# Summing the convolution taps of later groups in fp32r, with a stationary of full width, in an S4D and LoRA feed-forward kernel

## The chip, the cores and the metric

The kernel runs on one core of one Trainium2 chip. The metric is the device time of one execution in microseconds (us); for the kernel before it is the median of three runs. The profile is one further execution, recorded by the hardware profiler, with a time of its own.

## What is computed

The reference, cut to what matters. The input `x` is 128 batches by 64 channels (H) by 1024 positions (L); each channel is convolved with a kernel that is a sum over 64 complex states, masked by a length, and the result goes through a linear layer with a routed low-rank part.

```python
# S4D, per channel h
dtA = A * dt[:, None]
K = 2.0 * einsum('hn,hnl->hl', Cs, exp(dtA[:, :, None] * arange(L))).real   # N = 64 states summed
y = irfft(rfft(u_m, 2L) * rfft(K, 2L))[..., :L] + u_m * D[:, None]
y = y * mask
# feed-forward over the last axis
base = xf @ W_base.T + b_base
w = softmax of the top 2 of xf @ W_router.T, spread over 8 experts
lora = einsum('ter,te,eor->to', xf @ A.T, w, B) * 2
x = x + base + lora
```

## The kernel before

**Tiling.** The work goes by channel i = 0..63; one channel is a matrix of 128 batches (rows) by 1024 positions, in 8 chunks of 128. A "head" in the code is the loop body for one channel. Four heads (j = 0 to 3) are unrolled, and a group of four is one turn of the hardware loop: group 0 and the last group are written out, 14 turns lie between them. All five engines run their own instruction stream (`block.sync` and so on) in the order written; they meet only by semaphores.

**Convolution.** Within a chunk the convolution is a product with a 128 x 128 Toeplitz matrix of the first 128 taps (`toep`, `conv`, L963); what comes from earlier chunks goes through a state of 64 complex numbers: `input_product` (L953) projects each chunk on the states, a recurrence of VectorE and ScalarE (`state_step` L739 and L747, `cross_terms` L514 and L515) carries it from chunk to chunk, and L970 reads it out. Then VectorE masks (L752), and the masked `ym` goes through the linear layer, 1160 columns in three segments of 388, 388 and 384 (`linear`, L977), and the low-rank product (`lora`, L989: columns 248, 388, 388). In each head the next channel's convolution and the input product of the one after it stand in the middle of the linear layer.

**Number format.** Each product but a few is made of three fp32r matmuls: both operands are split into a high part (a copy to fp32r, by ScalarE) and a low part (the difference, by VectorE or GpSimd), and high*high, high*low and low*high are summed in PSUM. The transposes (L945, L984) and the sum of the taps are the plain fp32 ones.

**Tables and taps of a group.** Four channels at a time, tables of powers are made: angles on VectorE in head j = 0 (`angle_step`), Sin and Exp on ScalarE, then `powers` (L250, L251) and `tables` (L265 to L277) on GpSimd at the end of its head j = 0. They stand in `comb`, 128 partitions (2 channels by 64 states) by 2 parts (real, imaginary) by 2 pairs. The real part of `comb` from column FCOL on, once L268 has added the skip, holds each state's part of the taps; `taps_ready` says so. The taps are the sum over the 64 states, hence over partitions, and TensorE makes it: `sum_k` (L993 to L996) multiplies by `parity`, a stationary of two columns, ones in rows 0 to 63 of the first and in rows 64 to 127 of the second, and writes two rows by 256 columns of the PSUM tile `ps_h` (`k_bank`). VectorE splits that in high and low (`split_k`, L714 and L716), SyncE stores it to DRAM (`store_k`) and loads it back as Toeplitz matrices (`load_toep`).

**Order of work around it.** The order is written out by hand, in `head` of each engine. TensorE calls `sum_k(t + 1)` in head j = 1, after it has waited for `hwt_lo_ready` and ahead of `lora(2)` (L1074 to L1077), so 15 times in a run; the taps of group 0 are summed once at the start, into another bank (L1020). ScalarE in head j = 1 does the late states, then `weight` (L604), the high parts of y (L536), `hwt_hi` (L611) and the early states of a later channel. VectorE does the late states, `u_lo` (L726), `g_lo`, the routing (L764 to L778), masks, the low part of y's first half (L289), `hwt_lo` (L784), a state step, `split_k`, a state step, and the sums with x (L793).

```python
            def sum_k(g, sums=k_bank):
                pe.wait_ge(taps_ready, g + 1)
                pe.matmul(sums, parity[:], comb[:, 0, :, FCOL:FCOL + P], start=True,
                          stop=True).then_inc(k_summed, 1)
```

Of the kernel before, what the change touches and what calls it, by code (L numbers as in the profile page):

```python
# [7 lines left out]
F32 = mybir.dt.float32  # L8
F32R = mybir.dt.float32r
I32 = mybir.dt.int32  # L10
AX_X = mybir.AxisListType.X
ALU = mybir.AluOpType
ACT = mybir.ActivationFunctionType

P = 128
# [11 lines left out]
def s4d_lora_ffn(nc, x, xt, lengths, prm, skip, w_all, b_base, b2, out):  # L27
# [21 lines left out]
    GP = UNROLL // 2  # L49
    NPOS = P + 1  # L50

    LAM_RE, FCOL, LAM_IM = P, NPOS, 2 * NPOS
# [16 lines left out]
    with ExitStack() as ctx:  # L69
        def sb(name, shape, dt=F32):  # L70
            return ctx.enter_context(nc.sbuf_tensor(name, shape, dt))

        def sem(name):
            return ctx.enter_context(nc.semaphore(name))
# [13 lines left out]
        half_pi = sb("half_pi", [P, 1])  # L88
        preloaded = sb("preloaded", [P, 2])
        pos = sb("pos", [P, NPOS])  # L90
        parity = sb("parity", [P, 2])
        signs = sb("signs", [P, 2, GP])

        coef = sb("coef", [P, 6, HP])
# [38 lines left out]
        comb = sb("comb", [P, 2, GP, TROW])  # L133
# [16 lines left out]
        def bank(name):  # L150
            return ctx.enter_context(nc.psum_tensor(name, [P, BANK], F32))
# [2 lines left out]
        ps_y = [bank(f"ps_y{s}") for s in range(2)]  # L154
        ps_u = [bank(f"ps_u{s}") for s in range(2)]
        ps_h = bank("ps_h")
        k_bank = ps_h[0:2, P:P + GP * P]
        k_bank0 = ps_base[1][0:2, 0:GP * P]

# [11 lines left out]
        const_ready = sem("const_ready")  # L171
# [16 lines left out]
        sincos_ready = sem("sincos_ready")  # L188
        powers_ready = sem("powers_ready")
        taps_ready = sem("taps_ready")  # L190
        early_tab = sem("early_tab")
        tab_chain = sem("tab_chain")
        comb_ready = sem("comb_ready")
        tab_stored = sem("tab_stored")
        k_summed = sem("k_summed")
# [42 lines left out]
        def i_left(i, ahead):  # L238
            return not isinstance(i, int) or i + ahead < H
# [4 lines left out]
        def powers(engine, g):  # L244

            if not isinstance(g, int) or g > 0:
                engine.wait_ge(tab_stored, 64 * g)
                engine.wait_ge(k_summed, g)
            engine.wait_ge(sincos_ready, 3 * g + 3)
            engine.tensor_tensor(comb[:, 1, :, 0:NPOS], decay[:], sines[:], ALU.mult).then_inc(powers_ready, 1)  # L250
            engine.tensor_tensor(comb[:, 0, :, 0:NPOS], decay[:], cosines[:], ALU.mult).then_inc(powers_ready, 1)  # L251
            engine.wait_ge(powers_ready, 2 * g + 2)
# [33 lines left out]
        def low_y(engine, i, j, half):  # L286
            engine.wait_ge(y_hi_ready, 2 * i + half + 1)
            c = slice(half * HALF, (half + 1) * HALF)
            engine.tensor_tensor(y_lo[:, j % 2, c, :], ym[:, c, :], y_hi[:, j % 2, c, :].bitcast(F32),  # L289
                                 ALU.subtract).then_inc(y_lo_ready[half], 1)  # L290
# [182 lines left out]
        def _(act):  # L473
# [4 lines left out]
            def preload(function):  # L478
                c = 0 if function == ACT.Sin else 1
                act.activation(preloaded[:, c:c + 1], half_pi[:], function)  # L480

            def group_decay(g):
                act.wait_ge(decay_arg, g + 1)
                act.activation(decay[:], decay[:], ACT.Exp).then_inc(sincos_ready, 1)

            def group_sincos(g):
                act.wait_ge(angle_ready, 2 * g + 1)
                act.activation(sines[:], theta[:], ACT.Sin).then_inc(sincos_ready, 1)
                act.wait_ge(angle_ready, 2 * g + 2)
                act.activation(cosines[:], turns[:], ACT.Sin, scale=-1.0, bias=half_pi[:]).then_inc(sincos_ready, 1)  # L490

            def split_u(i, j, loads):
                act.wait_ge(xt_loaded[j % 2], loads)
                act.activation(u_hi[:, j % 2, :, :], xt_slot[:, j % 2, :, :], ACT.Copy).then_inc(u_hi_ready, 1)  # L494

            def split_g(i):
                act.wait_ge(g_turned, i + 1)
                act.activation(g_hi[:], ps_h[:, 0:P], ACT.Copy).then_inc(gf_hi_ready, 1)

            def split_f(j):  # L500
                act.activation(f_hi[:, j % 2, :], tab[:, j % UNROLL, FCOL + 1:FCOL + NPOS],
                               ACT.Copy).then_inc(gf_hi_ready, 1)
# [14 lines left out]
            def split_state(i, half):  # L517
                a, b = (0, HALF - 1) if half == 0 else (HALF - 1, NV)
                act.wait_ge(state_chain, STATE_STEPS * i + 2 * (b - 1))
                act.activation(s_hi[:, a:b, :], state[:, a:b, :], ACT.Copy).then_inc(s_hi_ready, 1)  # L520

            def early_states(i, j):
                first_state(i)
                for c in (1, 2):
                    cross_terms(i, j, c)
                split_state(i, 0)

            def late_states(i, j):
                for c in range(3, NV):
                    cross_terms(i, j, c)  # L530
                split_state(i, 1)
# [43 lines left out]
                    split_f(0)  # L575
            split_state(0, 1)
            preload(ACT.Exp)
            split_u(1, 1, 16)
            for u in range(HALF, HALF + 2):
                weight_high(u)  # L580
# [15 lines left out]
            def head(i, j, t=None):  # L596
                if i_left(i, 1):
                    late_states(i + 1, j + 1)
                if j == 0 and t is not None:
                    preload(ACT.Sin)  # L600
                    group_sincos(t + 1)
                    preload(ACT.Exp)
                act.wait_ge(below_ready, i + 1)
                act.activation(weight[:], below[:], ACT.Exp).then_inc(weight_ready, 1)  # L604
                if j == 0 and t is not None:
                    group_decay(t + 1)
                if i_left(i, 1):
                    split_y(i + 1, j + 1, 0)
                    split_y(i + 1, j + 1, 1)
                act.wait_ge(hw_turned, i + 1)  # L610
                act.activation(hwt_hi[:], ps_h[:, 0:P], ACT.Copy).then_inc(hwt_hi_ready, 1)  # L611
                if i_left(i, 2):
                    early_states(i + 2, j + 2)
                if i_left(i, 3):
                    loads = 16 * (H // 2) if t is None else 32 * t + 32 + 16 * ((j + 1) // 2)
                    if t is None:
                        loads = 16 * ((i + 3) // 2 + 1)
                    split_u(i + 3, j + 3, loads)
                    turned = 16 * (H // UNROLL) if t is None else 16 * t + 16 + 16 * ((j + 3) // UNROLL)
                    act.wait_ge(tab_loaded[(j + 3) % UNROLL], turned)  # L620
                    split_g(i + 3)
                    split_f(j + 3)
# [10 lines left out]
        def _(dve):  # L633
# [148 lines left out]
            def split_hw(i):  # L782
                dve.wait_ge(hwt_hi_ready, i + 1)
                dve.tensor_tensor(hwt_lo[:], ps_h[:, 0:P], hwt_hi[:].bitcast(F32),  # L784
                                  ALU.subtract).then_inc(hwt_lo_ready, 1)
# [115 lines left out]
            def head(i, j, t=None):  # L901
                g = None if t is None or j != 0 else t + 1
                if i_left(i, 1):
                    for c in range(3, NV):
                        state_step(i + 1, j + 1, c, g)
                if g is not None:
                    angle_step(g, 8)
                if isinstance(i, int) and i == 0:
                    dve.wait_ge(b2_hi_ready, 1)
                    dve.scalar_tensor_tensor(out=b2_lo[:], in0=b2_words[:], scalar=SCALING, in1=b2_hi[:].bitcast(F32),  # L910
                                             op0=ALU.mult, op1=ALU.subtract).then_inc(b2_lo_ready, 1)
                if i_left(i, 2):
                    split_u(i + 2, j + 2)
                    split_g(i + 2)
                route(i)
                if i_left(i, 1):
                    mask_y(i + 1, 0)
                    mask_y(i + 1, 1)
                    low_y(dve, i + 1, j + 1, 0)
                split_hw(i)  # L920
                if i_left(i, 2):
                    state_step(i + 2, j + 2, 1)
                    if j == 1 and t is not None:
                        split_k(t + 1)
                    state_step(i + 2, j + 2, 2)
                sum_out(i, j, 0)
                sum_out(i, j, 1)
                sum_out(i, j, 2)
# [10 lines left out]
        def _(pe):  # L939
# [50 lines left out]
                                   skip_group_check=True)  # L990
                mm.then_inc(lora_done, 1)

            def sum_k(g, sums=k_bank):  # L993
                pe.wait_ge(taps_ready, g + 1)
                pe.matmul(sums, parity[:], comb[:, 0, :, FCOL:FCOL + P], start=True,  # L995
                          stop=True).then_inc(k_summed, 1)  # L996

            def keep_warm(times):

# [17 lines left out]
            keep_warm(WARM)  # L1017
            turn_g(0, 0, 16)
            input_product(0, 0)
            sum_k(0, k_bank0)  # L1020
            keep_warm(WARM)
            pe.wait_ge(k_ready, 2)
            pe.wait_ge(toep_loaded[0], 16)
# [118 lines left out]
```

## Time and profile before

| what | value |
|---|---|
| median of three runs | 1226.51 us (1226.42, 1226.51, 1227.13) |
| time of the profiled execution | 1228.58 us |
| its span | 1226.8 us |
| TensorE matmul (PE) busy | 1198.6 us, 98% |
| weight loads (PEld) busy | 1145.4 us, 93% |
| VectorE (DVE) busy | 787.8 us, 64% |
| ScalarE (ACT) busy | 641.8 us, 52% |
| GpSimd (POOL) busy | 538.4 us, 44% |
| mean granted TensorE clock | 0.987 of full speed |

The span runs from the first recorded instruction to the last; the execution's own time is 1.8 us longer. Busy time of PE includes matmuls that overlap in the array, so the distance from one start to the next, and not the duration of a record, is what a matmul costs in a row of them. The fp32 matmul of the code shows as two instructions in the trace, an fp32r one as one.

### The profile page before, as it was taken

How to read it: one execution, taken by the hardware profiler on the slowest of the kernel's cores; microseconds unless marked ns; L12 is line 12 of the kernel's file. 1: busy time of each engine (PE TensorE's matmuls, PEld its weight loads, DVE VectorE, ACT ScalarE, POOL GpSimd, SP SyncE). 2: the span in 40 equal slices, each digit the busy share in tenths (PEclk: the TensorE clock that was granted, in tenths of full speed). 3: DMA queues.
4: the chain of work that ended last, by engine and by line, in shares of the span. 5: the costliest groups of instructions: out<-in, count | busy, mean ns of one | idle time of the engine just before them, and what ended most of it. 6: DMA issues, size and time to landing. Idle time of an engine off the chain costs nothing.

```text
span 1226.8 us, 22550 instructions
## 1 busy us (share of the span) xinstructions
PE 1198.6 (98%) x6568; PEld 1145.4 (93%) x6568; DVE 787.8 (64%) x2386; ACT 641.8 (52%) x1540; POOL 538.4 (44%) x517
## 2 busy tenths in 40 slices
PE   5799999999999999999999999999999999999998
PEld 4689999999999999999999999999999999999998
DVE  7866666566576666666566576666666566666563
ACT  5654645555464554655455464654655455464450
POOL 1363633535344453633535354453634535354331
PEclk7899999999999999999999999999999999999999
DMA  7323333424324323333423323333332423323310
GB/s 253 124 80 119 113 92 116 133 73 127 121 72 126 120 87 111 115 95 106 133 81 120 120 78 119 120 94 103 119 98 100 134 86 114 120 87 110 121 39 35
DMA packets 65861, 132.27 MB, mean 108 GB/s; under 512 B 6576, under 2 KB 40112, under 8 KB 65840
## 3 DMA queue, kind: packets, MB, share of 16 engines
q1 hardware_dynamic: 65840, 132.01, 33.6%
q8 instruction: 10, 0.16, 0.1%
q14 instruction: 11, 0.09, 0.0%
HBM read 89.82 MB, written 42.17 MB: 108 GB/s over the span
## 4 chain that ended last, share of the span: by engine, by line
PE 95%; DVE 2%; ACT 1%; DMA 1%; issue 0%; SPq 0%; DVEq 0%
PE ps_base L977 65%; PE ps_base L989 8%; PE ps_y L963 7%; PE ps_u L953 6%; PE ps_y L970 6%; PE ps_base L1011 1%; PE ps_h L995 1%; DMA w_words<-in_w_all_dram 1%; PE ps_h L984 1%; PE ps_h L945 1%; DVE w_lo L721 0%; DVE u_lo L726 0%; DVE state L747 0%; ACT ps_y L515 0%; ACT ps_y L514 0%
## 5 line engine op out<-in xcount | busy, mean ns | idle before, releaser
L977 PE MATMUL ps_base<-w_hi,y_hi 128*128 128x384 f32 x1512 | 522.7, 346 | 0.0
L977 PE MATMUL ps_base<-w_lo,y_hi 128*128 128x384 f32 x1512 | 512.4, 339 | 0.0
L977 PE MATMUL ps_base<-w_hi,y_lo 128*128 128x384 f32 x1512 | 511.6, 338 | 0.0
L283 POOL TENSOR_TENSOR s_lo<-state,s_hi 128x512 fp32r<-128x512 f32 x127 | 163.9, 1290 | 291.1 <-ACT s_hi L520 289.1
L977 PEld LDWEIGHTS ps_base<-w_hi,y_hi 128*128 128x128 f32 x1512 | 283.8, 188 | 4.6
L977 PEld LDWEIGHTS ps_base<-w_lo,y_hi 128*128 128x128 f32 x1512 | 284.6, 188 | 0.1
L977 PEld LDWEIGHTS ps_base<-w_hi,y_lo 128*128 128x128 f32 x1512 | 283.9, 188 | 0.0
L289 POOL TENSOR_TENSOR y_lo<-ym,y_hi 128x512 fp32r<-128x512 f32 x63 | 81.6, 1296 | 321.0 <-ACT y_hi L536 321.0
L747 DVE TENSOR_TENSOR state<-state,ps_y 128x128 f32<-128x128 f32 x384 | 110.2, 287 | 145.2 <-ACT ps_y L515 143.2
L514 ACT ACTIVATE ps_y<-state,tab 64x128 f32<-64x128 f32 x384 | 139.7, 364 | 104.2 <-DVE state L747 100.4
L536 ACT ACTIVATE y_hi<-ym 128x512 fp32r<-128x512 f32 x128 | 78.8, 633 | 147.6 <-DVE ym L752 147.6
L432 POOL TENSOR_TENSOR slots<-slots,bias_rows 128x1024 f32<-128x1024 f32 x64 | 155.3, 2426 | 0.0
L515 ACT ACTIVATE ps_y<-state,tab 64x128 f32<-64x128 f32 x384 | 142.2, 370 | 4.9
L739 DVE SCALAR_TENSOR_TENSOR state<-state,tab,ps_u 128x128 f32<-128x128 f32 x384 | 132.3, 344 | 8.7
L793 DVE TENSOR_TENSOR slots<-ps_base,slots 128x388 f32<-128x388 f32 (+1 forms) x192 | 96.2, 509 | 59.4 <-PE ps_base L989 58.5
L520 ACT ACTIVATE s_hi<-state 128x384 fp32r<-128x384 f32 (+1 forms) x128 | 74.2, 580 | 71.1 <-DVE state L747 71.1
L963 PE MATMUL ps_y<-u_hi,toep 128*128 128x512 f32 x256 | 101.7, 397 | 7.4 <-ACT s_hi L520 7.4
L604 ACT ACTIVATE weight<-below 128x8 f32<-128x8 f32 x64 | 13.1, 205 | 175.7 <-DVE below L766 175.7
L764 DVE COPY logit<-ps_base 128x8 f32<-128x8 f32 x64 | 10.6, 165 | 129.4 <-PE ps_base L977 129.4
L726 DVE TENSOR_TENSOR u_lo<-xt_slot,u_hi 128x1024 fp32r<-128x1024 f32 x64 | 84.7, 1324 | 0.0
L752 DVE TENSOR_TENSOR ym<-ps_y,mask_cols 128x512 f32<-128x512 f32 x128 | 81.7, 679 | 0.0
L494 ACT ACTIVATE u_hi<-xt_slot 128x1024 fp32r<-128x1024 f32 x64 | 66.8, 1044 | 2.5 <-DMA xt_slot<-in_xt_dram 2.5
(145 smaller groups left out, 1611.0 us busy)
## 6 DMA issues: line engine op xcount, KB each, us to landing
xt_slot<-in_xt_dram SPq DMA_DIRECT2D x64, 512.0 KB, 3.8
slots<-in_x_dram SPq DMA_DIRECT2D x64, 512.0 KB, 3.4
out_dram<-slots SPq DMA_DIRECT2D x63, 512.0 KB, 2.9
tab_dram<-comb SPq DMA_DIRECT2D x64, 129.5 KB, 2.5
toep<-k_dram SPq DMA_DIRECT2D x64, 128.0 KB, 3.2
tab<-tab_dram SPq DMA_DIRECT2D x63, 129.5 KB, 3.1
w_words<-in_w_all_dram SPq DMA_DIRECT2D x8, 580.0 KB, 9.6
b_words<-in_b_dram SPq DMA_DIRECT2D x1, 512.0 KB, 13.8
```

The costliest lines, as they stand in the source:

```text
L283: engine.tensor_tensor(s_lo[:, a:b, :], state[:, a:b, :], s_hi[:, a:b, :].bitcast(F32), ALU.subtract).then_inc(s_lo_ready, 1)
L432: pool.tensor_tensor(x_slot(j), x_slot(j), bias_rows[:], ALU.add).then_inc(x_biased, 1)
L514: act.activation(cross[0:N, :], state[N:P, c - 1, :], ACT.Copy, scale=lam[N:P])
L515: act.activation(cross[N:P, :], state[0:N, c - 1, :], ACT.Copy, scale=lam[0:N]).then_inc(cross_ready, 1)
L726: dve.tensor_tensor(u_lo[:, j % 2, :, :], xt_slot[:, j % 2, :, :], u_hi[:, j % 2, :, :].bitcast(F32), ALU.subtract).then_inc(u_lo_ready, 1)
L739: dve.scalar_tensor_tensor(out=state[:, c, :], in0=state[:, c - 1, :], scalar=tab[:, j % UNROLL, LAM_RE:LAM_RE + 1], in1=v_chunk(c), op0=A ...
L747: dve.tensor_tensor(state[:, c, :], state[:, c, :], cross, ALU.add).then_inc(state_chain, 1)
L752: dve.tensor_tensor(ym[:, c, :], ps_y[half][:].rearrange(chunked, c=HALF), mask_cols[:, c, :], ALU.mult).then_inc(y_masked, 1)
L793: dve.tensor_tensor(x_slot(j)[:, a:b], ps_base[s][:, 0:b - a], x_slot(j)[:, a:b], ALU.add).then_inc(out_ready[s], 1)
L963: pe.matmul(ps_y[half][:], toep[:, j % UNROLL, part, :], u[:, j % 2, c, :], start=(n == 0), stop=False)
L977: mm = pe.matmul(ps_base[s][:, 0:SEG[s + 1] - SEG[s]], y[:, j % 2, c, :], w[:, c, SEG[s]:SEG[s + 1]], start=(c == 0 and n == 0), stop=(c = ...
L989: mm = pe.matmul(ps_base[s][:, 0:b - a], h[:], w[:, a:b], start=False, stop=(n == 2), skip_group_check=True)
```

## The change

The first group's sum stays a plain fp32 matmul with two columns of `parity`. For the other 15 groups ScalarE rounds the taps to fp32r (`taps_hi`), VectorE takes the difference (`taps_lo`), and TensorE sums both with a 128 x 128 `parity_r`, whose other 126 columns are zero, into all 128 rows of `ps_h`. ScalarE's copy comes after its late states in head j = 1, VectorE's difference after the first half of `y_lo` and ahead of `split_hw`. GpSimd waits for `taps_lo` of the last group before it overwrites `comb`. `parity` grows from 2 to 128 columns, and its memset with it; ScalarE copies it to `parity_r` once at the start. The diff, cut to its core:

```diff
-        parity = sb("parity", [P, 2])
+        parity = sb("parity", [P, P])
+        parity_r = sb("parity_r", [P, P], F32R)
+        taps_hi = sb("taps_hi", [P, GP, P], F32R)
+        taps_lo = sb("taps_lo", [P, GP, P], F32R)
...
+        k_sums = ps_h[:, P:P + GP * P]
         k_bank = ps_h[0:2, P:P + GP * P]
...
             if not isinstance(g, int) or g > 0:
                 engine.wait_ge(tab_stored, 64 * g)
+                if not isinstance(g, int) or g > 1:
+                    engine.wait_ge(taps_lo_ready, g - 1)
                 engine.wait_ge(k_summed, g)
...
+            def split_taps(g):
+                act.wait_ge(taps_ready, g + 1)
+                if not isinstance(g, int) or g > 1:
+                    act.wait_ge(k_summed, g)
+                act.activation(taps_hi[:], comb[:, 0, :, FCOL:FCOL + P], ACT.Copy).then_inc(taps_hi_ready, 1)
...
             preload(ACT.Exp)
+            act.wait_ge(const_ready, 7)
+            act.activation(parity_r[:], parity[:], ACT.Copy).then_inc(parity_ready, 1)
             split_u(1, 1, 16)
...
+                if j == 1 and t is not None:
+                    split_taps(t + 1)
                 act.wait_ge(below_ready, i + 1)
...
                     low_y(dve, i + 1, j + 1, 0)
+                if j == 1 and t is not None:
+                    dve.wait_ge(taps_hi_ready, t + 1)
+                    dve.tensor_tensor(taps_lo[:], comb[:, 0, :, FCOL:FCOL + P], taps_hi[:].bitcast(F32),
+                                      ALU.subtract).then_inc(taps_lo_ready, 1)
                 split_hw(i)
...
-            def sum_k(g, sums=k_bank):
-                pe.wait_ge(taps_ready, g + 1)
-                pe.matmul(sums, parity[:], comb[:, 0, :, FCOL:FCOL + P], start=True,
-                          stop=True).then_inc(k_summed, 1)
+            def sum_k(g):
+                pe.wait_ge(taps_lo_ready, g)
+                pe.wait_ge(parity_ready, 1)
+                pe.matmul(k_sums, parity_r[:], taps_hi[:], start=True, stop=False)
+                pe.matmul(k_sums, parity_r[:], taps_lo[:], start=False, stop=True).then_inc(k_summed, 1)
...
-            sum_k(0, k_bank0)
+            pe.wait_ge(taps_ready, 1)
+            pe.matmul(k_bank0, parity[:, 0:2], comb[:, 0, :, FCOL:FCOL + P], start=True, stop=True).then_inc(k_summed, 1)
```

## Rows read from the trace of the kernel before

**Rows 1.** The page: busy times, granted clock by slice, the chain by line.
```profile
PE 1198.6 (98%) x6568; PEld 1145.4 (93%) x6568; DVE 787.8 (64%) x2386; ACT 641.8 (52%) x1540; POOL 538.4 (44%) x517
...
PEclk7899999999999999999999999999999999999999
...
PE ps_base L977 65%; PE ps_base L989 8%; PE ps_y L963 7%; PE ps_u L953 6%; PE ps_y L970 6%; PE ps_base L1011 1%; PE ps_h L995 1%; DMA w_words<-in_w_all_dram 1%; PE ps_h L984 1%; PE ps_h L945 1%; DVE w_lo L721 0%; DVE u_lo L726 0%; DVE state L747 0%; ACT ps_y L515 0%; ACT ps_y L514 0%
```

**Rows 2.** Windows, all engines: stretch, length, busy time (instructions) per engine, clock, DMA.
```profile
67.00:70.00 3.00, 3.00 (x10) 3.00 (x11) 1.87 (x6) 2.13 (x6) 3.00 (x2) 0.50 0.00 0
...
90.25:1000.00 909.75, 909.75 (x5030) 871.94 (x5029) 583.20 (x1766) 484.80 (x1175) 416.49 (x392) 1.00 0.34 108
```

**Rows 3.** The chain that ended last, around one tap sum: start, length, what.
```profile
160.67 0.52 PE ps_h L995 x2
161.19 1.07 PE ps_base L989 x6
```

**Rows 4.** The same view in a head without a tap sum.
```profile
106.10 0.88 PE ps_base L989 x6
```

**Rows 5.** Timeline of TensorE around that tap sum: start, duration, instruction.
```profile
160.33 0.34 PE L977 MATMUL ps_base<-w_hi,y_lo 128*128 128x388 f32 x1
160.60 0.59 PE L995 MATMUL ps_h<-comb,parity 128*2 128x256 f32 x2
161.12 0.38 PE L989 MATMUL ps_base<-b_hi,hwt_hi 128*128 128x248 f32 x1
161.34 0.28 PE L989 MATMUL ps_base<-b_lo,hwt_hi 128*128 128x248 f32 x1
```

**Rows 6.** Timeline of TensorE in a head without a tap sum.
```profile
123.96 0.34 PE L977 MATMUL ps_base<-w_hi,y_lo 128*128 128x388 f32 x1
124.13 0.28 PE L989 MATMUL ps_base<-b_hi,hwt_hi 128*128 128x248 f32 x1
124.25 0.27 PE L989 MATMUL ps_base<-b_lo,hwt_hi 128*128 128x248 f32 x1
```

**Rows 7.** The instructions of L995 after the start: duration min/median/max in ns.
```profile
L995 PEld LDWEIGHTS ps_h<-comb,parity x30: 80/82/83, 87.1 to 1115.7; 128*2 128x2 f32 x30
L995 PE MATMUL ps_h<-comb,parity x30: 377/377/378, 87.1 to 1115.9; 128*2 128x256 f32 x30
```

**Rows 8.** Timeline of weight loads: the first behind the tap sum at 87 us.
```profile
87.66 0.19 PEld L989 LDWEIGHTS ps_base<-b_hi,hwt_hi 128*128 128x128 f32 x1 [0.44 <-issue]
```

**Rows 9.** ScalarE: timeline in a head j = 1, and the durations of L488.
```profile
150.01 0.63 ACT L520 ACTIVATE s_hi<-state 128x512 fp32r<-128x512 f32 x1 [0.35 <-DVE state L747]
154.11 0.21 ACT L604 ACTIVATE weight<-below 128x8 f32<-128x8 f32 x1 [3.46 <-DVE below L766]
...
L488 ACT ACTIVATE sines<-theta x16: 402/404/405, 13.8 to 1089.4; 128x258 f32<-128x258 f32 x16
```

**Rows 10.** VectorE: timeline in the same head, and the durations of L250 and L726.
```profile
157.65 0.69 DVE L289 TENSOR_TENSOR y_lo<-ym,y_hi 128x512 fp32r<-128x512 f32 x1
158.90 0.29 DVE L784 TENSOR_TENSOR hwt_lo<-ps_h,hwt_hi 128x128 fp32r<-128x128 f32 x1 [0.55 <-ACT hwt_hi L611]
...
L250 DVE TENSOR_TENSOR comb<-decay,sines x1: 429/429/429, 14.6 to 14.6; 128x258 f32<-128x258 f32 x1
...
L726 DVE TENSOR_TENSOR u_lo<-xt_slot,u_hi x64: 1211/1218/2309, 12.3 to 1178.8; 128x1024 fp32r<-128x1024 f32 x64
```

**Rows 11.** GpSimd's timeline: the instruction that makes the taps ready.
```profile
148.28 0.19 POOL L268 TENSOR_TENSOR comb<-comb,cur 128x2 f32<-128x2 f32 x1
```

**Rows 12.** The start: timelines of GpSimd, ScalarE and VectorE.
```profile
1.15 0.20 POOL L412 MEMSET ident<- 128x128 f32 x1
...
34.02 1.04 ACT L494 ACTIVATE u_hi<-xt_slot 128x1024 fp32r<-128x1024 f32 x1
...
38.62 1.23 ACT L536 ACTIVATE y_hi<-ym 128x512 fp32r<-128x512 f32 x2 [1.43 <-DVE ym L752]
...
36.77 1.21 DVE L726 TENSOR_TENSOR u_lo<-xt_slot,u_hi 128x1024 fp32r<-128x1024 f32 x1
```

More of the change, by code:

```diff
@@ L190, in s4d_lora_ffn @@
         taps_ready = sem("taps_ready")
+        parity_ready = sem("parity_ready")
+        taps_hi_ready = sem("taps_hi_ready")
+        taps_lo_ready = sem("taps_lo_ready")
         early_tab = sem("early_tab")
```

## The prediction, made before the changed kernel was run

> **What bounds the kernel now.** I read the page first, then the windows, the chain that ended last, and the timelines of each engine around one tap sum. The page gives TensorE 98% of the span, and 95% of the chain is its; the tap sum (L995) is 1% of that chain [rows 1]. The windows show what kind of bound this is: from 90.25 to 1000 us the engine is busy for the whole 909.75 us at a granted clock of 1.00, while VectorE, ScalarE and GpSimd each have a third or more free [rows 2]. So in the loop nothing is waited for; the matmul stream is the time, and a microsecond taken out of it is a microsecond of the whole, as long as no other engine becomes late by that. The granted clock is at its upper level (2.4 GHz) in every slice after the first three [rows 1], and stays there through the tap sums, so there is no clock to win back.
>
> **What the tap sum costs on TensorE.** Records of matmuls overlap, so I count from start to start. In the chain, the pair of L995 takes 0.52 us and the six L989 behind it 1.07 [rows 3]; in a head without a tap sum the same six take 0.88 [rows 4]. So one sum costs 0.52 + 1.07 - 0.88 = 0.71 us. The timeline says the same another way: from the last L977 to the second L989 there are 161.34 - 160.33 = 1.01 us with the sum [rows 5] and 124.25 - 123.96 = 0.29 without it [rows 6]: 0.72. It also shows three parts. The pair starts 0.27 us after the last L977, where the normal step of that 388-column matmul is 0.17 (0.10 late); the two instructions take 160.60 to 161.12, 0.52; and the first L989 takes 0.22 to the next one where 0.12 is normal (0.10). The two edges are moments at which the stream doesn't run on: behind the sum the load unit had been idle for 0.44 us when it began the weights of the next matmul [rows 8], which were thus not loaded ahead. All 30 instructions of the 15 sums after the start lie at 377 to 378 ns [rows 7], so I take 0.715 for each.
>
> **What replaces it.** Two fp32r matmuls of 256 columns with a 128-column stationary. The nearest row is L989 with 248 columns, which has the same kind of operands and steps by 0.12 [rows 6]; the 388 columns of L977 step by 0.17, which is 0.44 ns a column [rows 6]. Between the two rows, 256 columns cost 0.118, two of them 0.235. I expect no edges, since everything around is then of one kind, as between L977 and L989 in rows 6. Saved: 0.715 - 0.235 = 0.48 us a group, times 15 = 7.2 us. From below, the edges could stay: 0.715 - 0.235 - 0.20 = 0.28, times 15 = 4.2. From above, 256 columns at 0.44 ns and nothing besides are 0.113 a matmul: 0.715 - 0.225 = 0.49, times 15 = 7.4. I take the value from the L989 rows, which are nearest in size and kind.
>
> **The weight loads.** A load of two columns took 82 ns [rows 7], one of 128 columns 0.19 us [rows 8]. If the wider loads stood in the open, the pair would pay 2 x 0.11 us more, and the saving would be 0.26 a group, 3.9 us in all, and the time 1222.6. But L989 loads for 0.19 us and yet steps by 0.12, so its loads run beside the stream [rows 6, 8], and I take nothing. The Trainium skill (TensorE: Matmul & The Clock Gate, LDWEIGHTS) prices a load by its columns alone, so that the old stationary is almost free and the new one costs 107 ns a time: a rule that speaks against this change. By it, with both loads in the open, the estimate would be 1219.3 + 30 x 0.107 = 1222.5 us; the trace agrees with the difference (0.19 against 0.082 us) but shows it hidden.
>
> **The added steps.** *ScalarE, taps_hi.* 128 x 256 elements; Sin over 258 columns took 0.404 us [rows 9], so 0.41. It comes after the late states: ScalarE is free from 150.64 until `below` releases it at 154.11, idle 3.46 [rows 9]. The taps are ready at 148.28 + 0.19 = 148.47 [rows 11], 2.2 us before ScalarE asks. Cost on the path: nothing; if that cover were gone, `weight` and with it the gates, hw and the low-rank product would be later by it. Its second wait, for the last group's sum, was met a whole group, some 73 us, before (14 groups from 87.1 to 1115.7 [rows 7]). *VectorE, taps_lo.* A tensor_tensor over 258 columns took 0.429 us [rows 10]. It stands between y_lo (to 158.34) and hwt_lo, ahead of which VectorE is idle for 0.55 [rows 10]: covered, with 0.12 to spare. Beside GpSimd such an instruction can be slower, at worst 2309 against 1218 ns [rows 10], which makes 0.81 and hwt_lo 0.26 late. Behind it are queued hwt_lo, a state step and split_k; TensorE asks for hwt_lo at 160.33 + 0.17 = 160.50, and it was there at 159.19, so 1.3 us of cover are left even for that. *TensorE's new wait* for taps_lo adds nothing: taps_lo is ahead of hwt_lo on VectorE, and hwt_lo is waited for just before. *GpSimd's added wait* is met three heads earlier. No DMA is added or moved. split_k gets its sum about 0.3 us earlier: it ended at 160.60 + 0.59 = 161.19 [rows 5], and the second new matmul would start at 160.50 + 0.12 = 160.62 and end 0.28 later like a 248-column one [rows 6], at 160.90. So VectorE's later work moves along with TensorE.
>
> **The start.** parity's memset grows to the size of ident's, 0.20 us [rows 12], so TensorE's first warming matmul begins up to 0.2 us later; nothing on the path hangs on it. parity_r is a ScalarE copy of 128 x 128, about 0.3 us, ahead of u_hi at 34.02. u_hi would end at 35.4 in place of 35.06; VectorE asks for it at 36.77, and ScalarE idles 1.43 us before y_hi at 38.62 [rows 12]. Nothing. What I can't exclude is that the moments at which the clock is granted shift in the first 70 us: a stretch of 3 us such as 67 to 70 ran at 0.50 [rows 2], the level of 1.2 GHz, and would take 1.5 us less or more at the other level. So 1.5 us each way.
>
> **Sum.** Against the profiled execution: 1228.58 - 7.2 = 1221.4 us (span 1226.8 - 7.2 = 1219.6). That execution lies 2.07 us above the median of the runs; the same saving from 1226.51 gives **1219.3 us**. A measurement of this kernel can tell about 0.2%, 2.45 us, from no change, so "faster" begins below 1224.06.
>
> **The rivals.** *The edges or the loads stay.* For it: the edges may come from the change of bank, from the semaphore or from the width of the stationary and not from fp32; against it: L989 with its own wait and bank has no edge in rows 6. It gives 4.2 us and 1222.3 (3.9 and 1222.6 with the loads in the open instead). *Only streamed columns count.* The pair took 0.52 us, 4.6 times the 0.113 of 256 columns at the pace of L977. If the true price is four times, 0.45, and what the trace shows beyond it is a fixed price of any sum put in between, the new pair of twice 0.113 saves only 0.225 a group, 3.4 us: 1223.1. For it: 4.6 is near 4; against it: the edges, as above. The Trainium skill (FP8 and Floating Point Precision, TensorE Precision Notes) states the rule behind it, that true fp32 makes four passes through the array; by that rule the trace agrees on the pair and has its edges over and above. *The gain is given back.* TensorE is 0.48 us earlier once per four heads, and another engine could be late there: VectorE's chain of split_k, state step and the sums with x is the nearest. For it: these sums start with no idle time. Against it: that chain is released by the tap sum itself and moves with it, and TensorE has a whole segment of work before it needs the bank. With all of it given back the time is 1226.5. *Slower.* VectorE runs strictly in order, so if taps_hi is not there when it arrives, hwt_lo is late and TensorE stands before the low-rank product. The first 1.3 us are slack and the next 0.48 only eat the gain: it decides from hwt_lo 1.8 us late on, that is from a taps_hi that is ready after 160.3 in place of 151.1 (158.90 + 1.8, less the 0.43 of taps_lo). Each further microsecond costs 15 us; at 2.3 us late the time would be 1226.5 + 15 x 0.5 = 1234. Against it: 7 us of margin for taps_hi before VectorE arrives, in rows 9 and 10. *The change does not do what it says*: a matmul in fp32r that still shows as two instructions of half the rate would cost 4 x 0.118 = 0.47 against the 0.52, and beside the edges' 0.2 only 0.05 would be won, 3.7 us and 1222.8; the L989 rows, same format, speak against it.
>
> **Chances.** The forecast 0.77; edges or loads stay 0.07; only columns count 0.04; format as before 0.02; given back 0.06; slower 0.04. The first four are faster by over 0.2%, 0.90 together, of which I give 0.01 to same for the clock of the start: faster 0.89, same 0.07, slower 0.04. The range is 1219.3 less 1.5 for the clock of the start, and up to 1222.9 to take in the partial gains: 1217.8 to 1222.9.
>
> **What would show it.** In the profile after: two matmuls of 128 x 256 on ps_h per group, with 128-column loads, from the last L977 to the second L989 0.53 us and not 1.01; no edge; hwt_lo at most 0.3 us later against hw; TensorE without idle time in the loop at a clock of 1.00; a group's period 0.48 us shorter. The prediction is wrong if the period shrinks by less than 0.3, if TensorE waits for VectorE before L989, or if the first 71 us have moved by more than 1.5.

## The result, and the profile after

The changed kernel takes 1217.35 us (median of four runs, 1217.1 to 1217.54) against 1226.53 for the kernel before (1226.42 to 1227.13): ratio 0.9924, 95% interval 0.9911 to 0.9936. That is 9.18 us less, where 7.2 were forecast, and 0.45 us below the range. The page of the changed kernel, where L1000, L1012, L1019 and L1020 are what L977, L989 and L995 were:

```profile
PE 1187.7 (98%) x6568; PEld 1144.5 (94%) x6568; DVE 793.8 (65%) x2401; ACT 646.4 (53%) x1556; POOL 541.4 (45%) x517
...
PEclk8799999999999999999999999999999999999999
...
PE ps_base L1000 66%; PE ps_base L1012 7%; PE ps_y L986 7%; PE ps_y L993 6%; PE ps_u L976 6%; DVE w_lo L740 1%; DMA w_words<-in_w_all_dram 1%; PE ps_h L1007 1%; PE ps_h L968 1%; DVE u_lo L745 0%; DVE state L766 0%; ACT ps_y L530 0%; DVE small L669 0%; ACT ps_y L529 0%; ACT y_hi L551 0%
```

The tap sum has left the chain's list, and so has L1011, a matmul of the start; the rest is within one point of rows 1. TensorE is still the bound, with no idle time in the loop and a clock of 1.00, as the windows show (stretch, length, busy time of each engine, clock, DMA):

```profile
67.00:70.00 3.00, 3.00 (x20) 2.96 (x19) 1.93 (x6) 2.14 (x5) 3.00 (x3) 1.00 0.00 0
90.25:1000.00 909.75, 909.75 (x5072) 879.77 (x5071) 592.89 (x1795) 492.70 (x1196) 423.25 (x395) 1.00 0.34 108
```

TensorE's timeline around the group's tap sum, to be read against rows 5:

```profile
157.94 0.33 PE L1000 MATMUL ps_base<-w_hi,y_lo 128*128 128x388 f32 x1
158.12 0.28 PE L1019 MATMUL ps_h<-taps_hi,parity_r 128*128 128x256 f32 x1
158.23 0.28 PE L1020 MATMUL ps_h<-taps_lo,parity_r 128*128 128x256 f32 x1
158.35 0.28 PE L1012 MATMUL ps_base<-b_hi,hwt_hi 128*128 128x248 f32 x1
158.46 0.28 PE L1012 MATMUL ps_base<-b_lo,hwt_hi 128*128 128x248 f32 x1
```

From the last linear matmul to the second low-rank one there are 158.46 - 157.94 = 0.52 us, and not 1.01: the sum costs 0.52 - 0.29 = 0.23 us, the edges are gone, and 0.49 us a group are saved where it stands. VectorE's timeline in the same head shows the added taps_lo (L941) in the idle time of before; 0.34 us of idle time are left ahead of hwt_lo:

```profile
155.14 0.69 DVE L298 TENSOR_TENSOR y_lo<-ym,y_hi 128x512 fp32r<-128x512 f32 x1
155.75 0.42 DVE L941 TENSOR_TENSOR taps_lo<-comb,taps_hi 128x256 fp32r<-128x256 f32 x1
156.50 0.29 DVE L803 TENSOR_TENSOR hwt_lo<-ps_h,hwt_hi 128x128 fp32r<-128x128 f32 x1 [0.34 <-ACT hwt_hi L630]
```

But the loop got shorter by more than that. The first and the last tap sum of the later groups, 14 groups apart:

```profile
85.27 0.28 PE L1019 MATMUL ps_h<-taps_hi,parity_r 128*128 128x256 f32 x1
...
1105.12 0.28 PE L1019 MATMUL ps_h<-taps_hi,parity_r 128*128 128x256 f32 x1
```

That is (1105.12 - 85.27) / 14 = 72.85 us a group. Before it was (1115.7 - 87.1) / 14 = 73.47 [rows 7]. So 0.62 us are gone from each group, 0.49 at the tap sum and 0.13 elsewhere. Laid side by side from one tap sum to the next, the two timelines drift apart by about 0.01 us at a time; nowhere is there a wait that has gone. A stretch of linear matmuls behind the first turn of the tables, from its first matmul to the next convolution, before:

```profile
163.71 0.42 PE L977 MATMUL ps_base<-w_hi,y_hi 128*128 128x384 f32 x1
...
172.27 0.39 PE L963 MATMUL ps_y<-u_hi,toep 128*128 128x512 f32 x1
```

and the same one after:

```profile
160.86 0.42 PE L1000 MATMUL ps_base<-w_hi,y_hi 128*128 128x384 f32 x1
...
169.39 0.39 PE L986 MATMUL ps_y<-u_hi,toep 128*128 128x512 f32 x1
```

8.56 us have become 8.53. **The experiments had to find what sets this pace.** Theory A: the addresses of the operands in SBUF, since the change's tensors push all that are allocated behind `parity` up by 3040 bytes a partition (a tensor takes a multiple of 32 bytes: `parity` grows from 32 to 512, and `parity_r`, `taps_hi` and `taps_lo` add 512, 1024 and 1024). Theory B: the spread part hangs on the sum itself or on the added work.

One thing had to be set aside. The profiled execution of before came to its first tap sum at 87.14 us, the one after at 85.27. That is not the change: in the runs below, kernels with the change came there between 84.35 (e4) and 87.10 (e3), and those without it between 85.02 and 86.67. One of them, e7, with the period of before, came there at 85.25 and took 1226.48 us in that execution. The stretch from 67 to 70 us ran at 0.50 of the clock in the one [rows 2] and at 1.00 in the other. So 1.89 of the 2.07 us by which the profiled execution of before lay above the median of its runs are this start (87.14 against 85.25 in e7).

### The profile page after: what moved, and what is told of

The parts are those of the page before. It is cut to its first block, busy times and chain, and to the rows that moved or that the text cites. A ratio compares the mean times of both kernels' runs of the same rounds, so it can differ in the third digit from the quotient of the medians.

```text
span 1215.7 us, 22609 instructions
## 1 busy us (share of the span) xinstructions
PE 1187.7 (98%) x6568; PEld 1144.5 (94%) x6568; DVE 793.8 (65%) x2401; ACT 646.4 (53%) x1556; POOL 541.4 (45%) x517
## 4 chain that ended last, share of the span: by engine, by line
PE 94%; DVE 3%; ACT 1%; DMA 1%; issue 0%; SPq 0%; DVEq 0%
PE ps_base L1000 66%; PE ps_base L1012 7%; PE ps_y L986 7%; PE ps_y L993 6%; PE ps_u L976 6%; DVE w_lo L740 1%; DMA w_words<-in_w_all_dram 1%; PE ps_h L1007 1%; PE ps_h L968 1%; DVE u_lo L745 0%; DVE state L766 0%; ACT ps_y L530 0%; DVE small L669 0%; ACT ps_y L529 0%; ACT y_hi L551 0%
## 5 line engine op out<-in xcount | busy, mean ns | idle before, releaser
L1000 PE MATMUL ps_base<-w_hi,y_hi 128*128 128x384 f32 x1512 | 521.7, 345 | 0.0
L1000 PE MATMUL ps_base<-w_lo,y_hi 128*128 128x384 f32 x1512 | 511.9, 339 | 0.0
L1000 PE MATMUL ps_base<-w_hi,y_lo 128*128 128x384 f32 x1512 | 511.3, 338 | 0.0
L1000 PEld LDWEIGHTS ps_base<-w_hi,y_hi 128*128 128x128 f32 x1512 | 284.0, 188 | 4.6
L1000 PEld LDWEIGHTS ps_base<-w_lo,y_hi 128*128 128x128 f32 x1512 | 284.2, 188 | 0.0
L1000 PEld LDWEIGHTS ps_base<-w_hi,y_lo 128*128 128x128 f32 x1512 | 284.2, 188 | 0.0
L298 POOL TENSOR_TENSOR y_lo<-ym,y_hi 128x512 fp32r<-128x512 f32 x63 | 84.8, 1347 | 315.9 <-ACT y_hi L551 315.9
```

Of the source, the lines that this page charges most:

```text
L1000: mm = pe.matmul(ps_base[s][:, 0:SEG[s + 1] - SEG[s]], y[:, j % 2, c, :], w[:, c, SEG[s]:SEG[s + 1]], start=(c == 0 and n == 0), stop=(c = ...
```

## The experiments

All were timed in five rounds beside the kernel before. The period is the distance of the first and the last L995 (or its successor) of the later groups by 14, from TensorE's timeline of the run's profile; the local cost is from the last linear matmul ahead of the sum to the second low-rank matmul, less the 0.29 us of rows 6.

| run | what | period, us | median, us (before beside it) |
|---|---|---|---|
| before | | 73.47 | 1226.53 |
| change | | 72.85 | 1217.35 (1226.53) |
| e1_layout | before, the change's addresses | 73.31 | 1224.56 (1226.81) |
| e2_late | change, before's addresses | 72.96 | 1218.92 (1226.81) |
| e3_narrow_r | change, 2-column fp32r | 72.81 | 1217.12 (1226.81) |
| e4_wide_f32 | change, 128-column fp32 | 73.04 | 1220.23 (1226.81) |
| e5_old_sum | change, old sum | 73.31 | 1224.13 (1226.56) |
| e6_shift32 | before, 32 bytes | 73.41 | 1225.66 (1226.56) |
| e7_shift3072 | before, 3072 bytes | 73.46 | 1226.58 (1226.56) |
| e8_high_only | change, one matmul | 72.73 | 1215.64 (1226.56) |
| e9_shift480 | before, 480 bytes | 73.31 | 1224.46 (1226.80) |
| e10_shift192 | before, 192 bytes | 73.28 | 1223.64 (1226.80) |
| e11_from_y | before, 3040 bytes ahead of y_hi | 73.21 | 1222.90 (1226.80) |
| e12_placed | change, placed like e11 | 72.75 | 1216.01 (1226.57) |

**Addresses alone, and the change without them.** e1 adds to the kernel before only room:

```diff
-        parity = sb("parity", [P, 2])
+        parity_room = sb("parity_room", [P, P])
+        parity = parity_room[:, 0:2]
+        spare_r = sb("spare_r", [P, P], F32R)
+        spare_hi = sb("spare_hi", [P, GP, P], F32R)
+        spare_lo = sb("spare_lo", [P, GP, P], F32R)
```

> The kernel before, with the change's tensors only allocated (parity 128 columns wide, three unused ones behind it), so that every later tensor stands at the address it has in the changed kernel. The changed kernel's loop period is 0.62 us shorter, of which 0.49 is seen at the tap sum and 0.13 is spread over the other matmuls. Theory A (the addresses of the operands set the pace of the stream): period 73.47 - 0.13 = 73.34 us, time about 1226.5 - 2 = 1224.5. Theory B (the spread part hangs on the sum or on the added work): period 73.47, time 1226.5.

It ran at 73.31 us a group and 1224.56 us in all, ratio 0.9983 (0.9974 to 0.9992): 2.25 us less than the kernel before (1226.81), with the same instructions. The first and the last sum in its timeline:

```profile
85.16 0.59 PE L999 MATMUL ps_h<-comb,parity_room 128*2 128x256 f32 x2
...
1111.45 0.59 PE L999 MATMUL ps_h<-comb,parity_room 128*2 128x256 f32 x2
```

e2 is the converse: in the changed kernel, `parity`, `parity_r`, `taps_hi` and `taps_lo` are allocated behind all other tensors.

```diff
-        parity = sb("parity", [P, P])
...
+        parity_old = sb("parity_old", [P, 2])
...
+        parity = sb("parity", [P, P])
...
         zeros = ym[0:H, 0:2, :]
```

> The changed kernel with its new tensors allocated behind all others, so that the old ones keep the addresses they had before. Theory A (addresses): period 72.84 + 0.13 = 72.97 us, time about 1219.3. Theory B: as the change, period 72.84 and 1217.4.

It ran at 72.96 and 1218.92 us (0.9938, 0.9924 to 0.9951). Both are theory A's values; B falls. At the addresses of before the new sum saves 73.47 - 72.96 = 0.51 us a group and 7.9 us in all, near to the 0.48 and 7.2 of the forecast. The placement gives the rest: e3 below, at the change's addresses and as fast as the change, ran in the same rounds as e2 and took 1217.12.

**What makes fp32 dear here.** Two runs take the two properties of the old sum apart, with the splits and the addresses of the change.

```diff
-                pe.matmul(k_sums, parity_r[:], taps_hi[:], start=True, stop=False)
-                pe.matmul(k_sums, parity_r[:], taps_lo[:], start=False, stop=True).then_inc(k_summed, 1)
+                pe.matmul(k_bank, parity_r[:, 0:2], taps_hi[:], start=True, stop=False)
+                pe.matmul(k_bank, parity_r[:, 0:2], taps_lo[:], start=False, stop=True).then_inc(k_summed, 1)
```

> The change with a stationary of two columns, in fp32r. If fp32 makes both the pair's price and the edges, this is as fast as the change, 1217.4 us, with 0.52 us from the last linear matmul to the second low-rank one. If the width of the stationary makes the edges (0.20 us a group), 15 x 0.20 = 3 us come back: 1220.4.

Two columns in fp32r are as fast as 128: period 72.81 against 72.85. TensorE and its weight loads around the sum (PEld is the load):

```profile
86.93 0.33 PE L1000 MATMUL ps_base<-w_hi,y_lo 128*128 128x388 f32 x1
87.10 0.28 PE L1019 MATMUL ps_h<-taps_hi,parity_r 128*2 128x256 f32 x1
87.22 0.28 PE L1020 MATMUL ps_h<-taps_lo,parity_r 128*2 128x256 f32 x1
87.34 0.27 PE L1012 MATMUL ps_base<-b_hi,hwt_hi 128*128 128x248 f32 x1
87.45 0.28 PE L1012 MATMUL ps_base<-b_lo,hwt_hi 128*128 128x248 f32 x1
```

```profile
86.93 0.08 PEld L1019 LDWEIGHTS ps_h<-taps_hi,parity_r 128*2 128x2 f32 x1
87.11 0.08 PEld L1020 LDWEIGHTS ps_h<-taps_lo,parity_r 128*2 128x2 f32 x1
87.22 0.19 PEld L1012 LDWEIGHTS ps_base<-b_hi,hwt_hi 128*128 128x128 f32 x1
```

The loads of 0.08 and of 0.19 us both begin while the matmul ahead still runs, and the step is 0.12 with either. So the full width of the new stationary neither costs nor saves anything in fp32r. (With the width, the number of PSUM rows written changes too, here and in e4 against e5; no run parts the two.)

```diff
-                pe.matmul(k_sums, parity_r[:], taps_hi[:], start=True, stop=False)
-                pe.matmul(k_sums, parity_r[:], taps_lo[:], start=False, stop=True).then_inc(k_summed, 1)
+                pe.matmul(k_sums, parity[:], comb[:, 0, :, FCOL:FCOL + P], start=True, stop=True).then_inc(k_summed, 1)
```

> The change with the sum in plain fp32 and a stationary of 128 columns; the splits are still made and not used. If fp32 makes price and edges: as the kernel before, 1.01 us from the last linear matmul to the second low-rank one and 1226.5 us (1224.5 where the spread 0.13 us a group comes from elsewhere). If the narrow stationary makes the edges: 0.81 us and 1221 to 1223.

Plain fp32 with 128 columns ran at 73.04 and 1220.23 us, with 0.72 us from the last linear matmul to the second low-rank one. It came out on the side of the second branch and beyond it: 0.81 and 1221 to 1223 had been named. Its timeline:

```profile
84.17 0.33 PE L1000 MATMUL ps_base<-w_hi,y_lo 128*128 128x388 f32 x1
84.35 0.59 PE L1019 MATMUL ps_h<-comb,parity 128*128 128x256 f32 x2
84.59 0.46 PE L1012 MATMUL ps_base<-b_hi,hwt_hi 128*128 128x248 f32 x1
84.89 0.28 PE L1012 MATMUL ps_base<-b_lo,hwt_hi 128*128 128x248 f32 x1
```

and its weight loads:

```profile
84.18 0.36 PEld L1019 LDWEIGHTS ps_h<-comb,parity 128*128 128x128 f32 x2
84.57 0.19 PEld L1012 LDWEIGHTS ps_base<-b_hi,hwt_hi 128*128 128x128 f32 x1
```

The pair starts 0.18 us after the last linear matmul, with its first load (84.18) ahead of it: no edge in front. Behind it the first L1012 still takes 0.30 us to the next, where 0.12 is normal, but the pair itself takes only 0.24 from start to start, and not 0.52. So only the whole can be priced: 84.89 - 84.17 - 0.29 = 0.43 us. The old sum in the same kernel is the other half of the comparison; it differs from e4 by `k_bank` and `parity[:, 0:2]` in the same call.

> The changed kernel with all its added steps (parity_r, taps_hi, taps_lo, their waits, its addresses), but the sum as before: plain fp32 with a stationary of two columns. The added steps cost nothing by the prediction, and the addresses give 0.16 us a group (the allocation alone ran at a period of 73.31): period 73.31 us, 1224.5 us, 1.01 us from the last linear matmul to the second low-rank one. If the added steps cost or the spread gain came from them, the period is off 73.31 by that. Against the run with 128 columns in fp32 (0.72 us in that place, period 73.04) it shows what the narrow stationary costs in fp32: 0.28 us a group.

It ran at 73.31 and 1224.13 us:

```profile
84.80 0.33 PE L1000 MATMUL ps_base<-w_hi,y_lo 128*128 128x388 f32 x1
85.07 0.59 PE L1019 MATMUL ps_h<-comb,parity 128*2 128x256 f32 x2
85.59 0.39 PE L1012 MATMUL ps_base<-b_hi,hwt_hi 128*128 128x248 f32 x1
85.81 0.28 PE L1012 MATMUL ps_base<-b_lo,hwt_hi 128*128 128x248 f32 x1
```

and its weight loads:

```profile
85.07 0.09 PEld L1019 LDWEIGHTS ps_h<-comb,parity 128*2 128x2 f32 x2 [0.25 <-issue]
85.59 0.19 PEld L1012 LDWEIGHTS ps_base<-b_hi,hwt_hi 128*128 128x128 f32 x1 [0.44 <-issue]
```

1.01 us again, so 0.72 for the sum, and neither the narrow weights nor the ones behind them are loaded ahead: each load starts with its matmul. This settles two things. The added steps on ScalarE, VectorE and GpSimd cost nothing: e5 has them all and its period is that of e1, which has none. And the 0.72 us of the old sum are 0.43 for plain fp32 and 0.29 (0.27 by the periods) for a narrow stationary **in** plain fp32; a narrow one in fp32r has no such price (e3). The Trainium skill (FP8 and Floating Point Precision, TensorE Precision Notes) states that true fp32 makes four passes. Four times the 0.113 us of 256 columns at the pace of L977 is 0.45, and 0.43 in e4 agrees with that. The rival that took all beyond four passes for a fixed price of any sum has fallen: with 128 columns in fp32 nothing is left beyond them, and with fp32r the two matmuls cost 0.23. Against e5, at the same addresses, the change saves 73.31 - 72.85 = 0.46 us a group, so the forecast's 0.48 lies between this and the 0.51 at the addresses of before.

**Does each matmul count?** e8 drops the L1020 matmul, so the low part of the taps is left out of the sum.

> The change without the second matmul, so the taps of the later groups are summed from their high parts alone (the low part of the sum is left out). If each matmul of 256 columns is paid in full by the whole, as the prediction has it: 0.118 us a group less, period 72.73, 15 x 0.118 = 1.8 us less than the change: 1215.6. If something else has become the bound: as the change.

Period 72.73, 0.12 less, and 1215.64 us, 1.7 less than the change. The stream is still the bound to the last matmul.

**Which address?** e6, e7, e9 and e10 put `spare`, an unused tensor of 32, 3072, 480 or 192 bytes a partition, ahead of `signs` in the kernel before; e11 puts 3040 bytes ahead of `y_hi` in place of that.

```diff
+        spare = sb("spare", [P, 120])
         signs = sb("signs", [P, 2, GP])
```

> The kernel before with 32 unused bytes a partition ahead of the tensors behind parity. The change moves them by 3040 bytes, which is an odd multiple of 32. If the fine alignment (32 against 64 bytes) sets the pace: period 73.31 us and 1224.5, as with the whole shift. If the coarse place does: 73.47 and 1226.5.

> The kernel before with 3072 unused bytes a partition in the same place: nearly the change's shift of 3040, but a multiple of 64 (and of 512). Fine alignment: 73.47 us and 1226.5, as before. Coarse place: 73.31 and 1224.5.

3072 bytes changed nothing (1.0001, 0.9992 to 1.0010), though they are within 32 bytes of the change's own 3040; so the coarse place is out. 32 bytes gave 73.41, between the two: the odd multiple of 32 is not the whole of it either. The ratio's interval holds 1 (0.9992, 0.9983 to 1.0001), but the period is told apart: e1, e5 and e9 agree on theirs to 0.01 us, and so do e7 and the kernel before.

> The kernel before with 480 unused bytes a partition where 3040 gave a period of 73.31 us, 32 gave 73.41, and 0 and 3072 gave 73.47. 480 is 3040 less 5 x 512. If the pace hangs on the address within 512 bytes: 73.31 us and 1224.5. If it hangs on more than that: another value.

> The kernel before with 192 unused bytes a partition, a multiple of 64 that puts the operands of the linear layer at multiples of 512 bytes. If only the odd multiple of 32 helps: 73.47 us and 1226.5. If the place within 512 matters otherwise, another period than 73.47; no theory of mine says which way.

480 bytes gave the period of 3040, 73.31, and 3072 that of 0: shifts that are equal within 512 bytes behave alike, in both pairs tried. Both pairs are equal within 128 and within 256 bytes as well, so the runs do not tell which of these distances it is. But 192 bytes, a multiple of 64, gave 73.28 and 1223.64 us, so alignment to 64 bytes is not what counts.

> The kernel before with 3040 unused bytes put ahead of y_hi, so that y_hi, y_lo and all behind them move as in the change, and x, xt, u and ym stay. If the stationaries of the linear layer (y_hi, y_lo) or the tables set the pace: 73.31 us and 1224.5. If the tensors ahead (x and xt, written by DMA, and u) do: 73.47 and 1226.5.

With only y_hi and what lies behind it moved, the period is 73.21 and the time 1222.90 us (0.9969, 0.9958 to 0.9980), better than with everything moved. So the gain comes from y_hi or tensors behind it, and my fixed choice of "73.31 or 73.47" missed: moving x, xt, u and ym along costs 0.10 a group.

The traces show where the time goes. Added up from start to start over the 14 groups, the steps of the linear layer (L977 and its successors) take 51.64 us a group in the kernel before and 51.65 in e7, but 51.50 in e1 and in e9: 0.14 of the 0.16 us. In e11 they take 51.46, and the convolution with the state's readout (L963, L970) 10.39 where before and e1 have 10.45 and 10.44. The pair of the tap sum takes 0.52 in all of them. Of what the linear layer reads, the streamed w_hi and w_lo are allocated ahead of `parity` and stand still in every run; only the stationaries y_hi and y_lo move.

**Both together.** e12 is the change with its new tensors and 480 unused bytes ahead of y_hi, and `signs` to `ym` where they were before.

> The change with the better placement of the last runs: x, xt, u and ym at the addresses of before, the new tensors and 480 unused bytes ahead of y_hi, so that y_hi and all behind it are shifted by 3552 bytes, the same place within 512 as in the run that moved them alone. If placement and the cheaper sum add up: period 72.96 (the change with the old addresses) - (73.47 - 73.21) = 72.71 us, and 1218.9 - 15 x 0.25 = 1215.1 us, below the change's 1217.4. If placement depends on more than the place within 512 bytes: between that and 1218.9.

It ran at 72.75 us a group and 1216.01 us (1215.85 to 1217.19), ratio 0.9914 (0.9900 to 0.9927), below the kernel before and by 1.3 us below the change's median. It was not run beside the change, and the intervals of the two ratios overlap; the period, 0.09 us shorter, is the firmer sign. It came within 0.04 us a group and 0.9 us in all of what adding up had promised.

## Why the prediction was wrong, point by point

**The bound: right.** No rival took the forecast's place: no gain was given back, no engine became late, and every partial gain would have been a smaller one. What is taken off TensorE comes off the whole: e8 drops one matmul and is 0.12 us a group shorter.

**The price of the old sum: right, and its parts half right.** 0.715 a group was read off correctly. The pair and its edges were put down to fp32 as a whole; in fact 0.43 are fp32 and 0.29 need the narrow stationary as well (e4, e5). The rival "only streamed columns count" had the 0.45 of four passes right and the rest wrong, which it took for a price of any sum.

**The new sum: right.** 0.235 foreseen, 0.23 measured, no edges. The reason given for that, that everything around is of one kind, was not tested alone. The weight loads in the open did not come: e3 and the change step alike, with loads of 0.08 and 0.19 us. The Trainium skill's price of a load by its columns (TensorE: Matmul & The Clock Gate, LDWEIGHTS) agrees with the difference of the records, 0.19 less 0.08 us, and the load is hidden here.

**The added steps: right.** taps_hi took 0.402 us and taps_lo 0.419, in the idle time named for them; e5 shows that together they cost nothing.

**The sum over all: the term that was left out.** The prediction costed only instructions. That the diff also moves every tensor allocated behind `parity` was not in it, neither as a term nor in the range. This is worth 0.16 us a group and 2.25 us by itself (e1), and 0.11 us a group and 1.6 us in the changed kernel (its 1217.35 against e2's 1218.92). Without it, at the old addresses, the change takes 1218.92 us, 0.4 us from the forecast of 1219.3 and inside the range. The range left 1.5 us below the forecast, for the start alone; the missing term of 1.6 us and the 0.4 us by which the change saved more at the old addresses come to 1.95 together and pass it by 0.45. The range's upper end of 1222.9 also left out one partial gain that the prediction itself had priced at 1223.1.

**The signs of being wrong.** One of them came: the first 71 us moved by more than 1.5, since the first tap sum of the profiled execution is 1.87 us earlier. It does not speak against the change's working, as the kernel before has both starts too (e7). The period shrank by 0.62 where 0.48 was named, and that was the sign of the missing term.

**What stays open.** Which tensor behind y_hi it is, and what it collides with, is not shown; nor whether the place within 512 bytes, or within 128 or 256, is a law beyond the pairs of shifts tried. As most of the gain lies in the linear layer, the reads of y_hi and y_lo as stationaries are the first candidates, against the reads and writes of other engines and of the DMA queues at that time; no run moved these one by one.

## What to carry to other kernels

Where TensorE is busy without a gap, price a matmul by the distance of starts, and look at what surrounds an odd one out: a plain fp32 matmul with a narrow stationary cost here three times the two fp32r matmuls that replaced it, and 0.29 of its 0.72 us were for the narrowness. A diff that allocates anything can move what is allocated behind it, and in this kernel, which streams at its limit, unused bytes alone gave up to 3.9 us, half of what the edit itself gave: run the kernel before with the same room added, and compare with that.

## What the runs showed of the hardware that was not expected

Adding unused bytes to SBUF, with every instruction unchanged, moved the loop's period between 73.47 and 73.21 us (0.35%) and the median time between 1226.6 and 1222.9. Weights of two columns are loaded ahead in fp32r (87.11 for the matmul at 87.22 in e3) and are not in plain fp32 (85.07 for the pair at 85.07 in e5), where those of 128 columns are (84.18 for the pair at 84.35 in e4); with the narrow ones the sum took 0.29 us more. What behind the placement costs or gives time is not known.
